# Destination one-hots as weights, and 18 ranked stretches in place of 16, in a graph network of one core

### Which function is being tuned?

```python
h1 = layernorm(x + gnn(x, edges, edge_attr))       # 200,000 edges, sorted by dst; two edge MLPs
def sage(x, src, dst):                             # 12,500 nodes, 64 features
    agg = segment_sum(x[src], dst, num_segments=N) * deg_inv
    h = agg @ Wl.T + bl + x @ Wr.T
    return relu(h / max(norm(h), EPS))
out = layernorm(h1 + sage(sage(h1, src, dst), src, dst))
```

### What was edited?

There are 18 ranked stretches (270 groups) and 121 gathered groups, without empty slots. In a step, the destination one-hot is cut in four parts of 128 columns; each is the weights of a matmul whose 192 moving columns are the three pieces of the 128 rows, so that a stretch's sum stands in PSUM by destination (four tiles of 128 x 192, two banks). After a stretch VectorE joins the three pieces into `whole` (six operations), TensorE turns it with four transposes, and VectorE adds the result to `acc` in one operation instead of three. ScalarE's copy of the middle piece is dropped. The gathered groups are spread evenly over all 1,764 steps, and the additions stand four steps behind the sums instead of two; their sums go to one bank instead of two.

```diff
-SBS = 16
+SBS = 18
...
-TABLE = PEG + SBS * POOLG
+TABLE = GROUPS
...
+REST = GROUPS - PEG
+LANE_BANKS = -(-SBS // 4)
+RINGS = -(-REST // POOLG)
 CHUNKED = STEPS // RING
 MID = 4
+LATE = 20
+TURNED = 10
...
-ZREP = 4
+ZREP = 8
...
+        ONES = 4
+        PSG = 1
+        take = [n * STEPS // REST + 10 for n in range(REST)]
+        added = [at + 4 for at in take]
+        due = {}
+        for n in range(REST):
+            due.setdefault(min(take[n], STEPS - 1), []).append(n)
+        filled = {}
+        for n in range(REST):
+            filled.setdefault(min(added[n], STEPS - 1), []).append(n)
+
+        order = []
+        for t in range(STEPS):
+            if t % BLOCKS == LATE and t > BLOCKS:
+                order.append(("dense", t // BLOCKS - 1))
+            order += [("rest", n) for n in filled.get(t, [])]
+        order.append(("dense", SBS - 1))
+        after = {what: k + 1 for k, what in enumerate(order)}
...
-            rows16 = tmp(f"rows16{layer}", [P, AR, 2, 4 * D], BF16)
+            rows16 = tmp(f"rows16{layer}", [P, AR, 2, PW], BF16)
...
-            midsum = tmp(f"midsum{layer}", [D, SPAN])
+            whole = tmp(f"whole{layer}", [P, SPAN // P, D])
...
-            psHM = bank[2:4]
-            psL = bank[4:6]
+            psT = bank[7]
+
+            def psN(i, c):
+                return bank[2 + 2 * (i % 2) + c // 2][:, c % 2 * PW:(c % 2 + 1) * PW]
+
+            def piece(i, half, k):
+                return bank[2 + 2 * (i % 2) + half][:, 0:2 * PW].rearrange("p (c k d) -> p c k d", c=2, k=XPCS)[:, :, k, :]
 
             def psG(slot):
-                return bank[6 + slot][0:D, 0:W]
+                return bank[6][0:D, slot * W:(slot + 1) * W]
...
-                    for i in range(SBS):
-                        for m in range(POOLG):
-                            if m == 0:
-                                pool.wait_ge(t_nidx, i + 1)
-                            pool.wait_ge(t_S, POOLG * i + (m + 1))
-                            for q in range(TILES):
-                                pool.wait_ge(t_at, BLOCKS * i + max((TILES * m + q) * BLOCKS // (TILES * POOLG) - AHEAD, 0) + 1)
-                                pool.sem_inc(t_open, 1)
-                                pool.indirect_dma_start(
-                                    out=gb1[:, m, q, :], out_offset=None, in_=frm[:, :],
-                                    in_offset=bass.IndirectOffsetOnAxis(ap=nidx[:, i % 2, m, q:q + 1], axis=0)).then_inc(t_gat[m], 16)
+                    for n in range(REST):
+                        m = n % POOLG
+                        if m == 0:
+                            pool.wait_ge(t_nidx, n // POOLG + 1)
+                        if n >= POOLG:
+                            pool.wait_ge(t_S, n - POOLG + 1)
+                        for q in range(TILES):
+                            pool.wait_ge(t_at, max((TILES * n + q) * STEPS // (TILES * REST) - AHEAD, 0) + 1)
+                            pool.sem_inc(t_open, 1)
+                            pool.indirect_dma_start(
+                                out=gb1[:, m, q, :], out_offset=None, in_=frm[:, :],
+                                in_offset=bass.IndirectOffsetOnAxis(ap=nidx[:, n // POOLG % 2, m, q:q + 1], axis=0)).then_inc(t_gat[m], 16)
...
-                    def compare(i, m):
-                        dve.wait_ge(t_S, POOLG * i + (before(ONE_SLOT, m) + 1 + POOLG))
-                        dve.tensor_tensor(oneh[:, ONE_SLOT[m], :, :], window_b,
-                                          rel[:, POOLG * i + PEG + m, :].unsqueeze(2).to_broadcast([P, TILES, W]),
+                    def compare(n):
+                        if n >= ONES:
+                            dve.wait_ge(t_S, n - ONES + 1)
+                        dve.tensor_tensor(oneh[:, n % ONES, :, :], window_b,
+                                          rel[:, PEG + n, :].unsqueeze(2).to_broadcast([P, TILES, W]),
                                           ALU.is_equal).then_inc(t_one, 1)
 
-                    def add_window(at, ps_v, width, i, n):
-                        dve.wait_ge(t_acc, ADDS * i + (n + ADDS))
+                    def add_window(at, ps_v, width, what):
+                        if after[what] > 1:
+                            dve.wait_ge(t_acc, after[what] - 1)
                         v = acc[0:D, bass.DynSlice(at, width)]
                         dve.tensor_tensor(v, v, ps_v, ALU.add).then_inc(t_acc, 1)
 
-                    def add_sums(i, m):
-                        at = dve.value_load(base_i[0:1, POOLG * i + PEG + m:POOLG * i + PEG + m + 1], min_val=0, max_val=N)
-                        dve.wait_ge(t_S, POOLG * i + (m + 1 + POOLG))
-                        add_window(at, psG(SUM_SLOT[m]), W, i, m)
+                    def add_sums(n):
+                        at = dve.value_load(base_i[0:1, PEG + n:PEG + n + 1], min_val=0, max_val=N)
+                        dve.wait_ge(t_S, n + 1)
+                        add_window(at, psG(n % PSG), W, ("rest", n))
+
+                    def join_pieces(i):
+                        dve.wait_ge(t_ap, BLOCKS * i + BLOCKS)
+                        if i >= 1:
+                            dve.wait_ge(t_turn, i)
+                        for half in range(2):
+                            dve.tensor_copy(whole[:, 2 * half:2 * half + 2, :], piece(i, half, 0)).then_inc(t_hm, 1)
+                        for k in (1, 2):
+                            dve.wait_ge(t_hm, 6 * i + 2 * k)
+                            for half in range(2):
+                                v = whole[:, 2 * half:2 * half + 2, :]
+                                dve.tensor_tensor(v, v, piece(i, half, k), ALU.add).then_inc(t_hm, 1)
 
                     def add_dense(i):
                         at = dve.value_load(base_i[0:1, SBG * i:SBG * i + 1], min_val=0, max_val=N)
-                        dve.wait_ge(t_ap, BLOCKS * i + BLOCKS)
-                        add_window(at, psL[i % 2][0:D, :], SPAN, i, POOLG)
-                        add_window(at, psHM[i % 2][0:D, :], SPAN, i, POOLG + 1)
-                        dve.wait_ge(t_ms, i + 2)
-                        add_window(at, midsum[:, :], SPAN, i, POOLG + 2)
+                        dve.wait_ge(t_turn, i + 1)
+                        add_window(at, psT[0:D, :], SPAN, ("dense", i))
...
-                    def middle(i):
-                        act.wait_ge(t_acc, ADDS * i + ADDS)
-                        act.wait_ge(t_ap, BLOCKS * i + BLOCKS)
-                        act.copy(midsum[:, :], psHM[i % 2][D:2 * D, :]).then_inc(t_ms, 1)
...
-                        pe.matmul(psHM[i % 2][:, :], rows16[:, j % AR, t % 2, 0:2 * D], at_dst[:, t % DR, :],
-                                  start=(b == 0), stop=(b == BLOCKS - 1))
-                        pe.matmul(psL[i % 2][:, :], rows16[:, j % AR, t % 2, 2 * D:4 * D], at_dst[:, t % DR, :],
-                                  start=(b == 0), stop=(b == BLOCKS - 1)).then_inc(t_ap, 1)
-
-                    def sums(i, m):
-                        pe.wait_ge(t_one, POOLG * i + (m + 1))
-                        k = before(SUM_SLOT, m)
-                        pe.wait_ge(t_acc, ADDS * i + ((k + 1 + ADDS) if k >= 0 else (k + POOLG + 1)))
-                        pe.wait_ge(t_gat[m], 64 * i + 64)
+                            pe.wait_ge(t_hm, 6 * (i - 1))
+                        for c in range(SPAN // P):
+                            last = pe.matmul(psN(i, c), at_dst[:, t % DR, c * P:(c + 1) * P], rows16[:, j % AR, t % 2, :],
+                                             start=(b == 0 and c % 2 == 0), stop=(b == BLOCKS - 1), skip_group_check=True)
+                        last.then_inc(t_ap, 1)
+
+                    def turn_whole(i):
+                        pe.wait_ge(t_hm, 6 * i + 6)
+                        if i >= 1:
+                            pe.wait_ge(t_acc, after["dense", i - 1])
+                        for c in range(SPAN // P):
+                            last = pe.transpose(psT[0:D, c * P:(c + 1) * P], whole[:, c, :], ident[:, :])
+                        last.then_inc(t_turn, 1)
...
```

More of the change, by code:

```diff
@@ L436, in _ @@
                 dve.memset(src_i[:, GROUPS:TABLE + POOLG, :], 0)
-                dve.memset(rel[:, GROUPS:TABLE, :], -1.0e6)
                 dve.memset(meta[:, :, :, :], 0.0)
@@ L447, in _ @@
                 dve.wait_ge(s_rowt, 1)
-                dve.memset(base0[:, GROUPS:TABLE], 0.0)
                 dve.tensor_copy(base0[:, 0:GROUPS], bank[4][0:1, 0:GROUPS]).then_inc(s_turned, 1)
@@ L1198, in _ @@
                 act.wait_ge(c_turned, 1)
-                for k in range(4):
+                for k in range(LANE_BANKS):
                     n = min(4, SBS - 4 * k)
@@ L1202, in _ @@
                              bank[1 + k][0:BLOCKS, 0:n * P].rearrange("b (s p) -> b s p", s=n)).then_inc(c_lane, 1)
-                act.wait_ge(c_lane, 4)
+                act.wait_ge(c_lane, LANE_BANKS)
```

(50 more changed lines are left out.)

### Where does the old version spend its time?

How to read it: one execution, slowest core, us unless ns; L and a number is a source line. 1 busy time by engine, 2 the same in 40 slices (tenths; PEclk the granted TensorE clock), 3 DMA queues, 4 the chain that set the end, 5 groups by cost and what they waited for, 6 DMA issues and landing times. The chain is left out here.

```text
span 7625.5 us, 142560 instructions
## 1 busy us (share of the span) xinstructions
PE 6712.5 (88%) x40064; PEld 5245.1 (69%) x40296; DVE 4552.1 (60%) x17372; ACT 2224.3 (29%) x4883; POOL 5904.4 (77%) x4715
## 2 busy tenths in 40 slices
PE   5888998998898998998898898989799997899995
PEld 4777877777787877877787787876455555455554
DVE  5777777777777777633333333326666664666666
ACT  2222222222222222222222222225333334333334
POOL 5888888888888888888888888874688885678876
PEclk7777777777777777767766767768899997999996
DMA  5333333333333333322222222223333334333234
GB/s 133 34 34 35 34 34 35 33 35 35 34 35 34 34 35 35 33 28 28 27 27 27 28 27 27 27 24 121 82 76 73 75 74 64 79 76 75 74 75 70
DMA packets 718022, 374.05 MB, mean 49 GB/s; under 512 B 550672, under 2 KB 668197, under 8 KB 717459
## 3 DMA queue, kind: packets, MB, share of 16 engines
q0 software_dynamic: 319648, 158.18, 20.8%
q1 hardware_dynamic: 395649, 210.89, 10.8%
q10 hardware_dynamic: 2482, 2.00, 0.1%
HBM read 289.60 MB, written 81.09 MB: 49 GB/s over the span
## 5 line engine op out<-in xcount | busy, mean ns | idle before, releaser
L666 POOL DMA_INDIRECT future<-sbuf,sidx x1564 | 2487.5, 1590 | 485.3 <-issue 457.9
L652 POOL DMA_INDIRECT gbuf<-in_x_dram,gidx x1564 | 1590.7, 1017 | 484.0 <-issue 469.2
L1574 PE MATMUL bank<-at_dst,rows 128*128 128x512 bf16 x3136 | 1201.6, 383 | 13.8 <-ACT rows L1539 1.3
L1572 PE MATMUL bank<-at_dst,rows 128*128 128x512 bf16 x2904 | 1115.5, 384 | 0.0
L1539 ACT CAST rows<-bank 128x384 bf16<-128x384 f32 x1568 | 749.6, 478 | 1227.6 <-PE bank L1558 1226.8
L1423 POOL DMA_INDIRECT gb<-x,nidx x640 | 789.5, 1234 | 246.8 <-issue 142.9
L1423 POOL DMA_INDIRECT gb<-h,nidx x640 | 788.9, 1233 | 239.9 <-issue 144.8
L1461 DVE TENSOR_SCALAR at_dst<-iota,metaf 128x512 bf16<-128x512 f16 x3136 | 941.2, 352 | 3.3 <-PE bank L1574 1.6
L978 PEld LDWEIGHTS bank<-w1pe,featT 96*128 96x128 f32 x3128 | 722.6, 269 | 305.8 <-issue 305.3
L979 PE MATMUL bank<-w1px,srcT 65*128 65x128 f32 x3128 | 815.7, 354 | 0.0
L978 PE MATMUL bank<-w1pe,featT 96*128 96x128 f32 x3128 | 815.7, 354 | 0.0
(11 more groups left out here) (260 smaller groups left out, 11113.6 us busy)
## 6 DMA issues: line engine op xcount, KB each, us to landing
laneb<-lanes SPq DMA_DIRECT2D x448, 224.0 KB
gbuf<-in_x_dram,gidx POOLq DMA_INDIRECT x1564
comb<-in_edge_attr_dram SPq DMA_DIRECT2D x391, 64.0 KB
future<-sbuf,sidx POOLq DMA_INDIRECT x1564, 3.2
blkb<-blkrow SPq DMA_DIRECT2D x240, 98.0 KB
future<-zero POOLq DMA_DIRECT2D x16, 800.0 KB, 17.9
fut<-future SPq DMA_DIRECT2D x100, 125.0 KB
gb<-x,nidx POOLq DMA_INDIRECT x644, 2.9
```

Of the source, the lines that this page charges most:

```text
L652: pool.indirect_dma_start(out=gbuf[:, b, q, :], out_offset=None, in_=x[:, :], in_offset=bass.IndirectOffsetOnAxis(ap=gidx[:, b, q:q + 1], ...
L666: pool.indirect_dma_start(out=future[q][:, :], out_offset=bass.IndirectOffsetOnAxis(ap=sidx[:, b, q:q + 1], axis=0), in_=sbuf[:, b, q, :], ...
L1572: pe.matmul(psHM[i % 2][:, :], rows16[:, j % AR, t % 2, 0:2 * D], at_dst[:, t % DR, :], start=(b == 0), stop=(b == BLOCKS - 1))
L1574: pe.matmul(psL[i % 2][:, :], rows16[:, j % AR, t % 2, 2 * D:4 * D], at_dst[:, t % DR, :], start=(b == 0), stop=(b == BLOCKS - 1)).then_in ...
```

### How fast was the old version?

| | |
|---|---|
| time, median of 3 (lowest to highest) | 7644.32 us (7633.04 to 7652.19) |
| span of the profiled execution | 7625.5 us |
| PE, PEld busy | 6712.5 us (88%), 5245.1 us (69%) |
| DVE, ACT, POOL busy | 4552.1, 2224.3, 5904.4 us |
| of these in 5400 to 6300 us (first layer): PE, DVE, ACT, POOL | 843.80, 592.67, 350.41, 721.75 us, clock 0.99 |
| of these in 6500 to 7400 us (second layer): PE, DVE, ACT, POOL | 839.13, 591.74, 348.77, 716.91 us, clock 0.98 |

### Faster or slower?

Change in run time: -3.3%.

The changed kernel takes 7393.51 us (median of 4, 7383.21 to 7400.60) against 7648.25 us for the kernel before in the same session: ratio 0.9667, 95% interval 0.9647 to 0.9688, or 255 us less. The profiled executions are 7393.4 and 7625.5 us long. The one of before was some 20 us faster than its median, so the two traces are only 232 us apart.

The account below looks back on a forecast made before the run. TensorE and GpSimd were taken as close in the layers, with VectorE third after the change. Two layers save 230 us and the edge stage costs 15: 7644 - 230 + 15 = 7430 us, 8 times in 10 between 7,320 and 7,540.

Parts of the forecast that it names:

- The step's price: In the two layers, 192-column matmuls at 0.08 us each bring a step from 0.51 to about 0.40 us.
- What bounds the layer before: In a layer of about 985 us, TensorE and GpSimd are close; TensorE waits some 55 us for gathered rows.
- The layer's sum: Three engines at 750 to 805 us replace a layer of 985; with imperfect overlap 870 us, 115 less.
- where the waits go: In the layers, TensorE's 805 us won't overlap perfectly with the other engines, so a layer takes 870 us.
- A denser VectorE would lengthen the gathers: In the layers, gathers starting in a one-hot run take 3.59 instead of 0.95 us; denser VectorE leaves fewer gaps.
- The edge stage: Before the layers, ranking 30 more groups at 0.3 to 0.6 us each gives 15 us back.
- The way to a slower end: In the layers, starved gathers keep steps at 0.63 us: 1,110 us a layer, near 7,900 us; chance of slower 0.04.

### Why was the prediction right in its number and where its steps missed?

The main cause: TensorE's work and its waits in the two layers both fell. A layer went from 998 to 856 us; of the 141 us, 96 are TensorE's busy time (930 to 834 us) and 45 its idle time (67 to 22 us). How much each part of the change gave depends on the order in which they are put in, because GpSimd and TensorE take turns as the bound. With the change's spread of the gathered groups and its additions four steps behind the sums, but the old 512-column matmuls and 16 stretches, the kernel took 7507.89 us, 136 less than before; the new matmuls took 94 more (7414.00), and the 18 stretches 20.5 more (7393.51). The same 18 stretches with the old matmuls took 7670.84 us: they only pay once a step is cheap.

- **The time.** Forecast 7,430 us in 7,320 to 7,540, measured 7393.51 us.
- **The step's price.** The prediction took 0.40 us for a step of five 192-column matmuls from the two source matmuls of a pair, 0.08 us each. A pair took 0.823 us at a granted clock of 1.00, 0.41 a step, where it had been 1.03 a pair. The price was right but for its rounding, which puts 1,764 steps at 706 us where 0.823 a pair makes 726. The Trainium skill, "TensorE: Matmul & The Clock Gate", section "Back-to-back issue gap", has columns / 2.4 + 2.5 ns for a matmul by itself at full clock, 82.5 ns for 192; the trace agrees with 82.3. For a stream of weight loads and matmuls, as this one is, the same section has about 131 ns at 512 columns; in the kernel before, the four of 512 columns took 0.87 us of a pair, some 217 ns each, and the measurement decides.
- **What bounds the layer before.** The prediction called TensorE and GpSimd close, and worked the gain out from TensorE. The traces say more: GpSimd was the bound, with TensorE close behind. Waits of the kernel before in 5600 to 6200 us:

```profile
POOL gb L1423 <- issue: 87.2, 286, 0.3
...
PE bank L1584 <- DMA gb<-x,nidx: 32.9, 32, 3.0
POOL gb L1423 <- DVE at_dst L1461: 32.0, 105, 0.3
```

  No gap between two gathers was longer than 0.3 us, PE waited for their rows, and 640 gathers at 1.53 us (600 us / 391) are 982 of the layer's 998. By this reading a cheaper step alone would have gained little, and the fewer and shorter gathers made room for it; the new matmuls on the old spread weren't run. With the new matmuls and 16 stretches GpSimd was the bound outright: 604 gathers at 1.44 us are 872 us, and the layer took 871.5.
- **The layer's sum.** It had 805 us for PE and 65 of losses, 870 in all, 115 less than before. Measured were 834 us busy and 22 idle, 856 in all, 141 less. The work was put some 30 us too low and the losses some 40 us too high; the two misses offset each other in part, so that the number came nearer than its terms did. VectorE, put at 790 us, was busy 706.
- **The step that failed: where the waits go.** The prediction took all of the fall from 985 us as one of busy time, let the losses grow from 55 to 65 us a layer, and gave the additions four steps behind the sums no term. The idle time fell instead, from 67 to 22 us. Four steps instead of two are worth 79 us with the old matmuls and 16 stretches: 7507.89 us against 7587.20. What it is worth with the new matmuls wasn't tried. With two, VectorE waited 162.6 us of 600 for sums instead of 63.4 and a gather took 1.222 us instead of 1.091. The even spread without the empty slots gave another 81.5 us against a kernel with the same zero tile. What of that is the 36 gathers fewer (604 in a layer instead of 640), the distances, or the later dense addition wasn't tried. An estimate: at 1.53 us each, 36 gathers are 55 us a layer where GpSimd is the bound, and the layers fell by 44 us, so the fewer gathers can account for all of it.
- **A denser VectorE would lengthen the gathers.** It didn't: VectorE's busy share rose from 66% (396.31 of 600 us) to 83% (500.63), and the gathers fell from 1.234 to 1.146 us. The stall itself is there. Of the 197 gathers of the kernel before in 5600 to 5900 us, 32 took over 1.3 us, where most take 0.95. All 32 overlapped work of VectorE, which says little, as 122 of the other 165 did too; but 25 of the 32 ended within 0.9 us of the end of a run of `TENSOR_SCALAR` one-hots, against 57 of the 165. So does this one of the kernel after, 3.93 us long, beside one-hots that end at 5827.68:

```profile
5823.88 3.93 POOL L1433 DMA_INDIRECT gb<-x,nidx  x1 [0.30 <-issue]
```

```profile
5824.62 1.65 DVE L1469 TENSOR_SCALAR at_dst<-iota,metaf 128x512 bf16<-128x512 f16 x6
...
5826.56 1.12 DVE L1469 TENSOR_SCALAR at_dst<-iota,metaf 128x512 bf16<-128x512 f16 x4
```

  The Trainium skill, "SBUF — State Buffer", section "Who interferes with whom", says that a VectorE instruction in a two-port mode and GpSimd exclude each other: whoever issues first has the shared ports for the whole instruction. The trace agrees as far as it shows which gathers are long, though this one was held over several instructions in a row, of some 0.3 us each. But what counted was not VectorE's share but the order: gathers that had slack, and additions that didn't make VectorE stand still and then run without a gap. That the slack is what shortened them is argued from the two kernels with additions two and four steps behind, not shown gather by gather.
- **The edge stage.** Forecast 15 us for ranking 30 groups more. In the traces the layers begin 55 us later. One line that the prediction passed over, the zero tile of half the width, costs 22.9 us when put alone into the kernel before, which then starts its first edge group 20 us later. The ranking itself can't be seen: with the small tile and the new spread, the three kernels with 16 stretches began the layers at 5418.5, 5421.7 and 5423.5 us, and three with 18 at 5418.4, 5425.8 and 5428.1. The kernel before with the small tile alone began them at 5409.22 us, so 36 of the 55 us come without any part of the new layers. The other 9 to 19 us lie within the spread of executions (before: 7630.79 to 7663.90 us); as the kernels that rank no more groups than before have 9 to 14 of them too, the traces don't bear out the 15 us for the ranking, and I leave them open.
- **The way to a slower end.** It needed today's 0.63 us a step for 12% more steps. The step became cheaper and PE waited 13 us of 600 for rows, so it didn't occur. VectorE had idle time left, 99 us of 600. With the old matmuls 18 stretches cost 163 us, through the price of the steps and not through starved gathers: PE never waited there.

### What carries over to other kernels?

When two engines are both near full, look at which work orders them: an in-order engine that waits for a result (here VectorE for a sum) also holds up everything it releases, and moving that wait two steps later was worth 79 us here, with the old matmuls, without less work anywhere. Price a trade of steps against gathers for each engine apart, since the same 18 stretches lost 163 us with one matmul shape and gained 20.5 with the other. Read every line of a diff, also those far from its subject: a tile made smaller for space cost 23 us at the kernel's start.

### What did the runs show of the hardware?

- Matmuls of 192 columns with new weights each time follow each other every 0.082 us (ten in 0.823 us, granted clock 1.00); PEld was busy 566.55 us of 600 beside them and cost nothing that shows.
- The sixteenth of 16 stores issued by GpSimd waited 46.0 us when each was cut into eight pieces a partition, and not at all with four. What it waited for isn't in the profile, and stays open.
- A wait can cost TensorE more than its own time. After 2.18 us without rows the next gathered group of the kernel after took 0.99 us instead of 0.68, and two source matmuls 0.50 instead of 0.33. The granted clock was 0.52 in these two microseconds, near the lower of its two levels (1.2 of 2.4 GHz). It isn't so after every wait: in 5500 to 6200 us, eight of eleven groups that had waited for rows, up to 2.05 us, took 0.65 us. The group, the matmuls behind it, and the window of 5878 to 5880 us:

```profile
5877.97 0.99 PE L1596 MATMUL bank<-oneh,gb 128*64 128x64 f32 x8 [2.18 <-DMA gb<-x,nidx]
5878.89 0.50 PE L1565 MATMUL bank<-wide,at_src 128*128 128x192 bf16 x2
```

```profile
5878.00:5880.00 2.00, 2.00 (x16) 1.82 (x17) 0.66 (x2) 0.48 (x1) 1.68 (x2) 0.52 0.15 33
```

  With the fourth matmul of each step left out, PE waited 60 us of 600 for rows instead of 13, and the granted clock of the stretch was 0.95 instead of 0.99.
